# Moving the second router's vector work, the logits and one set of statistics to other places in a two-layer kernel

## The diff under test

Five things change. The statistics of batch 1 for the second layer move from before the end of the first attention's third unit's work to behind batch 0's normalisation and the last weights' low parts, and the low parts of batch 0's rows move ahead of the last addition of the first attention. The square roots of the second layer's deviations are taken for batches 1 and 2, then for batch 3 apart, and so is the reciprocal. The logits of the second router, formerly one block of 32 matmuls, are issued batch by batch between the steps of the first unit. The choice of the second expert, the counts, the rows, the table and the weights each move to a unit of their own, the last three into pair 1, which is unrolled. The first transposes of the second expert stage go to PSUM bank 7 instead of bank 6, and TensorE's wait ahead of them is for additions instead of copies.

```diff
-            if isinstance(u, int) and u == 1:
+            if isinstance(u, int) and u == 2:
                 pe.wait_ge(L[1].counted, 1)
...
                 scores(0, 1)
+                beside(1)
                 turn(2)
                 turn(3, then=2)
                 scores(2)
+                beside(2)
                 turn(4, then=3)
                 scores(3)
+                beside(3)
...
-                nc.tensor.transpose(bank[6][:, 0:P], xs[:, par, :], ident[:, :]).then_inc(M1.xt, 1)
+                nc.tensor.transpose(bank[7][:, 0:P], xs[:, par, :], ident[:, :]).then_inc(M1.xt, 1)
...
-            elif b < 2:
-                t1 = slice(QT, NT) if b else t
+            elif b != 2:
+                t1 = slice(QT, 3 * QT) if b == 1 else t
...
-            def logits():
-
-                pe.wait_ge(s_foldc, 3)
-                for b in range(B):
-                    pe_logits(pe, 1, b)
+            def logits(b):
+
+                if b == 0:
+                    pe.wait_ge(s_foldc, 3)
+                pe_logits(pe, 1, b)
...
             def counts():
-                pe.wait_ge(A1.res, 1)
+                pe.wait_ge(A1.res, 2)
                 pe_counts(pe, 1)
 
             pair(0, between=counts)
-            with pe.Fori(1, PAIRS // 2) as p:
+            pair(1)
+            with pe.Fori(2, PAIRS // 2) as p:
                 pair(p)
             u = B * PAIRS // 2
             pe.wait_ge(A1.v, u + 1)
             pe.wait_ge(A1.sm, 2 * QT * (u + 1))
-            pe.wait_ge(A1.y, u)
+            pe.wait_ge(A1.res, u - 1)
             pe.wait_ge(s_w2s, B * (PAIRS // 2 - 1))
             moe1_pe(pe)
...
-            act_std(act, 1, 1, B - 1)
+            act_std(act, 1, 1, 2)
             act_qk(act, A1, 0, 0)
+            act_std(act, 1, B - 1)
...
                 low_parts(PAIRS - 1)
+                layer1_stats(1)
                 layer1_stats(2)
+                dve.wait_ge(L[1].xnT, 1)
+                V.tensor_tensor(xn_low[:, 0:T], xnT[:, 0:T], xn_high[:, 0:T].bitcast(F32), ALU.subtract).then_inc(s_xl, 1)
...
-                if b == 2:
-                    layer1_stats(1)
...
-            dve.wait_ge(L[1].xnT, 1)
-            V.tensor_tensor(xn_low[:, 0:T], xnT[:, 0:T], xn_high[:, 0:T].bitcast(F32), ALU.subtract).then_inc(s_xl, 1)
             layer1_stats(3)
...
+            def centre_half(p, b):
+                return centre(2 * p + b // 2, range(b % 2 * 2, b % 2 * 2 + 2)).then_inc(s_w2s, 1)
+
             pair(0, {0: lambda: (dve_logits(dve, 1), dve_choose(dve, 1)),
-                     1: lambda: centre_first(0),
-                     2: lambda: (dve_tiles(dve, 1), dve_slots(dve, 1)),
-                     3: lambda: (dve_rows(dve, 1), centre_first(1))})
-            with dve.Fori(1, PAIRS // 2) as p:
-                pair(p, {b: lambda b=b: centre(2 * p + b // 2, range(b % 2 * 2, b % 2 * 2 + 2)).then_inc(s_w2s, 1) for b in range(B)})
-            dve_table(dve, 1)
-            dve_weights(dve, 1)
+                     1: lambda: dve_choose_second(dve, 1),
+                     2: lambda: centre_first(0),
+                     3: lambda: (dve_tiles(dve, 1), dve_slots(dve, 1))})
+            pair(1, {0: lambda: (centre_half(1, 0), dve_rows(dve, 1)),
+                     1: lambda: (centre_half(1, 1), dve_table(dve, 1)),
+                     2: lambda: (centre_half(1, 2), dve_weights(dve, 1)),
+                     3: lambda: (centre_half(1, 3), centre_first(1))})
+            with dve.Fori(2, PAIRS // 2) as p:
+                pair(p, {b: lambda b=b: centre_half(p, b) for b in range(B)})
             dve.wait_ge(s_we1, 32)
             dve.wait_ge(A1.e, 2 * QT * (B * PAIRS // 2 + 1))
             moe1_dve(dve)
```

More of the change, by code:

```diff
@@ L493, in pe_lead, with pe_unit @@
                     behind(qt)
-        def pe_unit(pe, A, u, b, wT, lead=True, before=None, staged=None, while_copied=None):
+        def pe_unit(pe, A, u, b, wT, lead=True, before=None, staged=None, while_copied=None, beside=lambda b: None):
             nb = (b + 1) % B
@@ L502, in out @@
                 if callable(before):
-                    before()
+                    before(0)
                 elif A.H == 2:
@@ L1007, in step @@
                         act.wait_ge(M1.u, j + 3)
-                    nc.scalar.activation(xsT[:, s, :], bank[6][:, 0:P], ACT.Copy).then_inc(M1.xe, 1)
+                    nc.scalar.activation(xsT[:, s, :], bank[7][:, 0:P], ACT.Copy).then_inc(M1.xe, 1)
                 if ok1(j - 1):
@@ L1191, in dve_choose, with dve_first_best, dve_choose_second @@
                 link(dve, ins)
[L1193 to L1198, removed]
+            dve_first_best(dve, oh1)
             if l == 0:
-                first_best(oh1)
                 V.tensor_copy(chosen[:, :, :], oh1[:, :, :]).then_inc(L[l].mask, 1)
[L1203 to L1210, removed]
+        def dve_first_best(dve, onehot):
+            V = nc.vector
+            link(dve, V.scalar_tensor_tensor(key[:, :, :], ex[:, :, :] if onehot is oh2 else lg[:, :, :], 0.0, iota_e[:, :, :],
+                                             ALU.is_ge, ALU.mult))
+            link(dve, V.tensor_reduce(idx[:, :], key[:, :, :], AX.X, ALU.min))
+            link(dve, V.tensor_tensor(onehot[:, :, :], iota_e[:, :, :], over_e(idx[:, :]), ALU.is_equal))
+        def dve_choose_second(dve, l):
+            V = nc.vector
+            link(dve, V.scalar_tensor_tensor(ex[:, :, :], oh1[:, :, :], NEG, lg[:, :, :], ALU.mult, ALU.add))
+            link(dve, V.tensor_reduce(mx2[:, :], ex[:, :, :], AX.X, ALU.max))
+            V.tensor_tensor(ex[:, :, :], ex[:, :, :], over_e(mx2[:, :]), ALU.subtract).then_inc(L[l].shifted, 1)
+            dve.wait_ge(L[l].shifted, 1)
+            dve_first_best(dve, oh2)
+            V.tensor_tensor(chosen[:, :, :], oh1[:, :, :], oh2[:, :, :], ALU.add).then_inc(L[l].mask, 1)
         def dve_weights(dve, l):
@@ L1556, in pair @@
                             before=logits if first else p + 1 if b == 1 else None,
+                            beside=logits if first else lambda b: None,
                             staged=p + 2 if b == B - 1 and not end else None)
-                    if between is not None and b == 1:
+                    if between is not None and b == 2:
                         between()
             def counts():
-                pe.wait_ge(A1.res, 1)
+                pe.wait_ge(A1.res, 2)
                 pe_counts(pe, 1)
             pair(0, between=counts)
-            with pe.Fori(1, PAIRS // 2) as p:
+            pair(1)
+            with pe.Fori(2, PAIRS // 2) as p:
                 pair(p)
@@ L1627, in pair @@
                              stage_next=p + 1 if b == B - 2 and not end else None, stage_out=p if b == 0 else None)
-                    if between is not None and b == 1:
+                    if between is not None and b == 2:
                         between()
             pair(0, between=lambda: (act_exp_logits(act, 1), act_counts(act, 1)))
-            with act.Fori(1, PAIRS // 2) as p:
+            pair(1)
+            with act.Fori(2, PAIRS // 2) as p:
                 pair(p)
```

## The program it belongs to

```python
xn = _layernorm(x, axis=-1)
x = x + _L0_attn_ref(xn, ...) + _L0_ffn_ref(xn, ...)      # 1 head; top-1 of 8 experts, 7 routed
xn = _layernorm(x, axis=-1)
x = x + _L1_attn_ref(xn, ...) + _L1_ffn_ref(xn, ...)      # 16 heads of 64; top-2 of 8 experts
# the second expert layer
logits = xt @ Wr + br
p = softmax(logits); probs, idx = top_k(p, 2); probs = probs / probs.sum(-1)
h = layernorm(relu(xt @ W1[e] + b1[e])) * g1[e] + be1[e]
y = layernorm(relu(h @ W2[e] + b2[e])) * g2[e] + be2[e]
out = sum over the two chosen experts of probs * y
```

## Baseline

| what | value |
| --- | --- |
| median of 3 runs | 672.46 us (672.12 to 674.56) |
| the profiled execution's own time | 676.91 us |
| its span | 675.1 us |
| TensorE matmuls busy | 642.6 us, 95% of the span |
| VectorE busy | 469.7 us, 70% |
| ScalarE busy | 418.0 us, 62% |
| GpSimd busy | 193.6 us, 29% |
| chain that ended last, by engine | PE 70%, DVE 16%, issue 6%, ACT 5% |
| mean granted TensorE clock | 0.987 |

### Its profile

The page is one execution under the profiler, slowest core; times in us unless marked ns, Lnnn a source line. Parts: engine busy times, 40 slices in busy tenths (PEclk is TensorE's granted clock), DMA queues, the critical chain, the costliest instruction groups (busy, mean ns, idle before and its releaser), DMA issues.

```text
span 675.1 us, 16342 instructions
## 1 busy us (share of the span) xinstructions
PE 642.6 (95%) x4716; PEld 421.7 (62%) x4717; DVE 469.7 (70%) x1756; ACT 418.0 (62%) x1140; POOL 193.6 (29%) x317
## 2 busy tenths in 40 slices
PE   5999999998999999999999799999889999999996
PEld 3666777766675656565656376766656565656563
DVE  5474555547938887777777688888857676767675
ACT  3433443356547676767676576666666777776763
POOL 1044000057200057500000056666667690000000
PEclk9899999999889999999999799999999999999999
DMA  9991111115820001100000011111112100000001
GB/s 290 288 268 44 40 44 43 32 39 149 321 64 1 2 32 52 52 0 0 0 0 0 19 41 51 51 47 50 33 37 55 52 0 0 0 0 0 1 18 47
DMA packets 47873, 38.23 MB, mean 57 GB/s; under 512 B 4883, under 2 KB 41555, under 8 KB 47702
## 3 DMA queue, kind: packets, MB, share of 16 engines
q1 hardware_dynamic: 44326, 31.20, 15.4%
q0 software_dynamic: 3072, 6.30, 3.2%
q10 hardware_dynamic: 432, 0.20, 0.1%
HBM read 25.35 MB, written 12.33 MB: 56 GB/s over the span
## 4 chain that ended last, share of the span: by engine, by line
PE 70%; DVE 16%; issue 6%; ACT 5%; DVEq 1%; DMA 1%; POOL 1%; POOLq 0%; ACTq 0%
PE bank L415 11%; PE bank L400 11%; PE bank L452 10%; PE bank L352 7%; PE bank L373 5%; PE bank L477 5%; DVE sm L1051 4%; PE bank L733 3%; ACT sm L1003 3%; PE bank L720 3%; PE bank L718 2%; PE bank L747 2%; PE bank L748 2%; PE bank L757 2%; DVE hst L1029 2%
## 5 line engine op out<-in xcount | busy, mean ns | idle before, releaser
L563 ACT ACTIVATE pr<-sm,nmax 128x128 f32<-128x128 f32 (+3 forms) x272 | 149.9, 552 | 26.4 <-DVE nmax L624 24.7
L624 DVE CUSTOM_DVE_ANT_0 sm<-bank,maskw 128x128 f32<-128x128 f32 (+3 forms) x272 | 121.3, 488 | 14.5 <-issue 11.6
L644 DVE SCALAR_TENSOR_TENSOR resid<-bank,rinv,resid 128x128 f32<-128x128 f32 x264 | 74.1, 342 | 55.2 <-PE bank L477 48.4
L569 ACT ACTIVATE prT<-bank 128x512 f32<-128x512 f32 x100 | 58.3, 583 | 81.7 <-PE bank L415 81.6
L415 PE MATMUL bank<-ident,pr 128*128 128x128 f32 x680 | 97.6, 281 | 4.2 <-DVE prT L430 2.1
L415 PEld LDWEIGHTS bank<-ident,pr 128*128 128x128 f32 x680 | 74.6, 142 | 38.5 <-issue 19.3
L400 PE MATMUL bank<-kT,qT 64*64 64x128 f32 (+3 forms) x1024 | 91.9, 451 | 0.0
L452 PE MATMUL bank<-prT,vv 128*64 128x128 f32 (+3 forms) x512 | 76.0, 439 | 0.0
L733 PE MATMUL bank<-wreg,hT 128*128 x496 | 69.5, 283 | 3.4 <-DVE moe_rows L1061 2.8
L452 PEld LDWEIGHTS bank<-prT,vv 128*64 128x64 f32 x512 | 31.7, 136 | 55.0 <-issue 55.0
L733 PEld LDWEIGHTS bank<-wreg,hT 128*128 128x128 f32 x496 | 60.1, 191 | 8.4 <-issue 5.3
(11 more groups left out here) (200 smaller groups left out, 1077.7 us busy)
## 6 DMA issues: line engine op xcount, KB each, us to landing
moe_rows<-sorted SPq DMA_DIRECT2D x62, 64.0 KB, 1.8
made<-moe_rows SPq DMA_DIRECT2D x62, 64.0 KB, 1.6
sorted<-zeros SPq DMA_DIRECT2D x1, 2560.0 KB, 16.2
wreg<-in_L_ffn_W_dram SPq DMA_DIRECT2D x1, 2048.0 KB, 11.4
wreg<-in_L_ffn_b_dram SPq DMA_DIRECT2D x1, 2048.0 KB, 15.9
wreg<-in_L_ffn_w_gate_dram SPq DMA_DIRECT2D x1, 1792.0 KB, 8.9
wreg<-in_L_ffn_w_up_dram SPq DMA_DIRECT2D x1, 1792.0 KB, 13.2
wreg<-in_L_ffn_w_down_dram SPq DMA_DIRECT2D x7, 256.0 KB, 7.4
```

Of the source, the lines that this page charges most:

```text
L563: nc.scalar.activation(pr[:, par, h, q_off(qt):q_off(qt) + n], sm[:, qt % 2, h, 0:n], ACT.Exp, bias=nmax[:, par, c:c + 1], scale=-1.0, acc ...
L569: copy_turned(A, g, lambda d, s: nc.scalar.activation(d, s, ACT.Copy)).then_inc(A.tc[g], 1)
L624: nc.vector.tensor_tensor_reduce(sm[:, qt % 2, h, 0:n], scores_at(qt, h), maskw[:, T - n:T], A.scale, 3e38, ALU.add, ALU.min, nmax[:, par, ...
L644: ins = nc.vector.scalar_tensor_tensor(t, out_bank(A, h)[:, bass.ts(qt, P)], rinv[:, 2 * qt + h:2 * qt + h + 1], t, ALU.mult, ALU.add)
```

## Measured

New time over old: 0.9955, so close to no change.

The changed kernel took 670.88 us (median of 20 executions, 669.08 to 671.68); the kernel before took 673.17 us beside it (20 executions, 671.81 to 674.68). The ratio is 0.9955, with a 95% interval of 0.9944 to 0.9967: the change saves 0.45%, or 3.0 us of the 672.46 us (672.46 x 0.0045), and by the interval 2.2 to 3.8 us. The ratio is taken over all executions of both kernels; the two medians alone differ by 2.3 us.

What follows compares the result with a forecast made beforehand. TensorE, busy 95% of the span, was taken to bound the kernel, so only its idle or slow places could give time: 1.4 + 1.7 + 1.4 + 0.6 = 5.1 us, hence 667.4 us, range 665.0 to 670.4 us.

Steps and rivals of the forecast that it cites:

- The expert stage's start: Second expert stage: TensorE's 3.04 us idle shrinks by 1.4 us with the table early; 0.6 us for the clock staying up.
- The logits: Unit 0: spread logits end the slow transposes (1.91 against 1.04 us); with the halved choice of experts, 1.7 us gained.
- The passage between the layers: End of first attention: batch 1's statistics moved behind the copy let it and the normalisation go 1.2 us earlier; 1.4 us.
- The sum: Whole kernel: 1.4 (passage) + 1.7 (logits and choice) + 1.4 (table) + 0.6 (clock) = 5.1 us gained.
- The strongest way to a slower end: Pair 1: moved work overruns VectorE's slack, delaying four units about 1.5 us each: 678 us; slower by over 0.5%: 0.04.

## Afterwards

### Why the prediction was right in its direction and too high in its sum

The measured gain is 3.0 us (ratio 0.9955, interval 0.9944 to 0.9967); 5.1 us were forecast. **The cause of the gain is two parts of the change: the table of experts and the weights, taken from between the last unit and the second expert stage, and the logits issued batch by batch.** With both put back as they were, the kernel took 1.0016 times the time before (0.9997 to 1.0035), and the kernel before with only these two took 0.9945 (0.9925 to 0.9965). How the gain divides between the two is less certain: with either put back alone the interval overlaps that of the whole change.

- **The expert stage's start, forecast as 1.4 us of idle and a chance worth 0.6 us that the clock stays up: right in the idle, not shown in the clock.** TensorE's idle fell from 3.04 to 1.48 us, because VectorE's table was done over 100 us earlier and only the last scaling of the down weights, which ends 0.32 us before TensorE starts, was still waited for. With the table put back alone the idle was 3.05 us, the first tile's down matmul came 1.56 us later, and the ratio was 0.9972 (0.9957 to 0.9987), 1.1 us worse than the change's. The clock fell there with the table put back, at no cost beyond the idle; it also fell in the kernel before with only the two parts, behind the short idle, where the stretch to the first down matmul took 13.62 us instead of 12.66 us. So the early table does not keep the clock up by itself. The other bank and the other wait at this place add nothing that shows: the idle is 1.48 us without them as well.
- **The logits, forecast 1.7 us with the choice of experts: the mechanism was right, but it was priced as a fixed cost.** The forecast was that TensorE runs slowly behind the block of narrow matmuls. With the block put back alone, the transposes behind it took 1.92 us instead of 1.04 us, unit 0 lost 1.52 us, and the ratio was 0.9976 (0.9956 to 0.9996), 1.4 us worse than the change's. But in a profile of the kernel with block and table both put back, the transposes behind the same block took 1.04 us, and unit 0 took 13.49 us against 13.58 us with the logits spread. So the block itself cost nothing there; what costs is the clock that falls behind it, in three of the four profiles of kernels with a block and in none of the four without one. Dividing the choice of experts, which I counted with it, adds nothing to the spread logits: units 1 to 4 take 45.45 us with both (246.36 - 200.91) and 45.42 us in the kernel before with table and logits moved but the choice in one piece (247.53 - 202.11); before it was 45.78 us. With block and table put back and the choice still divided it was 45.43 us (246.98 - 201.55), so either of the two gives these 0.33 us.
- **The passage between the layers, "I count 1.4 us in all": this step failed.** The forecast was that moving the statistics of batch 1 behind the copy of the probabilities frees TensorE by as much as it frees the copy. The copy did come 1.2 us earlier and TensorE's wait for it fell from 2.12 to 0.95 us. But the statistics were moved, not removed, and behind the passage TensorE waits for VectorE again: compared with the same kernel with the passage put back, the first projection came 1.00 us earlier, and unit 0 only 0.33 us, because of a new wait of 0.61 us for batch 1's normalised rows and a longer one behind it (1.06 us against 0.92 us). I followed the time to the first projection and not to the next wait for the same engine. With the passage put back alone the kernel took 0.9945 of the time before (0.9927 to 0.9963), no worse than with it.
- **The sum.** The idle that went is 1.56 us at the expert stage, 0.33 us in the passage and 0.33 us in units 1 to 4, together 2.2 us. The other 0.8 us of the 3.0 are not idle time; they fit the higher clock (its median over the executions was 0.995 with the change and 0.991 and 0.992 in the two series in which it was recorded for the kernel before). But that split was worked out, not measured by a run of its own, and the interval of the gain, 2.2 to 3.8 us, reaches down to the idle alone. I had read prices at the low clock from one execution of 676.91 us, although the median beside it was 672.46 us. That gap of 4.4 us was the sign that this profile held costs which most executions don't pay in full: the passage, for one, took 27.56 us in it (190.39 - 162.83) and 26.11 us at the full clock in the kernel with the passage put back (188.55 - 162.44).

The ratio puts the changed kernel at 669.4 us (672.46 x 0.9955), inside the range of 665.0 to 670.4 us but near its slow end; the width of the range, and not the sum, covered the passage and the prices at the low clock. The gain of 0.45% also fell on the side to which I gave 0.26, within 0.5%, and not on the one to which I gave 0.70, though the interval of the gain (0.33 to 0.56%) holds both.

The strongest way to a slower end, VectorE's work in pair 1 overrunning its slack, did not come: from the end of units 1 to 4 to the last values ahead of the expert stage both kernels took the same time within 0.06 us.

What decides in which executions the clock falls is open. A shorter idle doesn't prevent it by itself: at the start of the expert stage the clock fell in all four profiles with 3.04 or 3.05 us of idle, but also after 1.49 us (logits in one block) and after 1.48 us (the two parts alone), and it did not after the 1.48 us of the profiles with the whole change and with the passage as before.

### What to carry to other kernels

Compare the profiled execution's own time and mean granted clock with the median before reading prices from it; a stretch at the lower clock is a cost of that execution, to be weighted by how often it comes. When work is moved off a wait on an engine that the next stage also waits for, follow it to the next wait on that engine before counting the gain. Work that only prepares a later stage, as the table does, belongs where its engine idles, not on the last stretch before that stage.

### What the runs showed of the hardware

The same program has several times, and they go largely with its clock: 32 executions of the kernel before ranged from 671.99 to 676.99 us, the six shortest with a mean granted clock of 0.994, the seven longest with 0.987 to 0.990. In the eight profiles the clock fell at a few places, and at none of them in all: behind the block of narrow logits matmuls (three of the four profiles with a block), at the expert stage's start (six of eight), at the end of the first attention (0.79 from 168 to 176 us in both profiles of the kernel before, but 1.00 in two other kernels with the same wait of 2.12 us), between 20 and 30 us (five of eight, with and without the change), and once near 485 us.

A block of 8-column matmuls that keeps TensorE busy by the profile (3.63 us without a gap) was followed by the lower of the two levels, 1.2 instead of 2.4 GHz: in the profile with the block put back alone, the granted clock was 0.89 over the 15 us from 190 us on, and the eight transposes behind the block took 1.92 us, against 1.04 us where the clock stayed up behind the same block. Two profiles of one kernel, the one before, differ as well: 0.89 and 0.77 over these 15 us. The Trainium skill, "TensorE: Matmul & The Clock Gate", Part 1, calls the number of slow matmuls at a kernel's start "run-variable" for one and the same kernel; these two profiles show the like in the middle of a kernel.
